# Two attention and mixture-of-experts layers on one core: the scatter of the rows ends two groups earlier, and first pieces of the expert stage and of the following attention half are moved ahead of what stood before them

## The chip, the cores and the metric

The kernel runs on one core of one Trainium2 chip. The metric is the device time of one execution in microseconds. Three runs of the kernel before gave a median of 1108.27 us.

## The reference, cut to what matters

The input is `x` of 8 x 512 x 128 in float32. Two layers follow each other. Each normalizes `x`, computes attention with 16 heads of 8 channels on it (causal in layer 0, full in layer 1), a mixture of eight experts beside it, and adds the product.

```python
xn = layernorm(x)
s = attention(xn)                                    # 16 heads, d = 8, softmax over 512 keys
g = silu(mixture(xn))                                # layer 0: best expert of 8, relu, own layer norm
x = x + s * g                                        # layer 1: best 2 of 8, gelu, plus a shared expert
# one expert: h = act(rows @ W1[e] + b1[e]); y = h @ W2[e] + b2[e]   (128 -> 512 -> 128)
```

## The kernel before, in words

Each layer (L = 0, 1) runs through projection and routing, the first half of the attention (`attention(0)`), the expert stage, and the second half of the attention (`attention(HALF)`). One batch of `x` has four groups `g` of four heads, so a half has 16 groups; they are counted through as t = 4b + g, t = 0 to 15 before the expert stage and t = 16 to 31 behind it. Nothing is scheduled by a planner. Each engine has its own list of instructions, written out by hand, and semaphores hold the engines together. The order in a list is therefore the order of its engine.

**A group of the attention.** For the group that is due, TensorE computes score tiles (L1075, into the three PSUM banks 0 to 2, one of 512 columns per step, 10 steps in layer 0 and 16 in layer 1), and ScalarE takes the exponential of each into `PT` (L836, counted by `exp_done`). For the group two ahead, TensorE computes a first pass of scores (`first_pass`, L1002, banks 3 to 5) from which VectorE takes row maxima (`row_max`, L1326, counted by `s_used`). The maxima are turned, split in two bf16 parts and written into rows of `Qs` by four small DMAs (`maxima`, L363). `weighted_v` (L1035, bank 6) multiplies `PT` by the values; some of its pieces belong to the group behind. At the end of a group ScalarE copies bank 6 (`o_copy`, L798), TensorE turns it (`o_T`, L1020, bank 7) and VectorE takes the reciprocals and, in layer 0, scales (`normalize`, L1341, L1346). In layer 0, GpSimd masks the blocks on the diagonal (`keep_causal`, L587, four times per group). `Qs` and `Ks` of the next batch are loaded by `load` (L343, four DMAs of 96 KB).

**Scatter.** `beside` spreads the indirect DMAs of GpSimd over the groups: `scatter` (L575) writes 128 rows each into the experts' order in `xs_d`, 32 of them in layer 0 and 64 in layer 1, evenly over the 16 groups of the first half. The expert stage waits until all have landed. `gather` brings the results back in the second half.

**The expert stage** works on units of 256 rows, 23 in layer 0 and 39 in layer 1, with two sets of buffers (`par` 0 and 1). For unit j TensorE does `turn` (L1142, two transposes of the rows `xe` into bank `par`), `up` (L1150, eight recorded matmuls into banks 2, 3 or 4, 5) and `down` (L1160, sixteen, bank 6 or 7). VectorE does `head` (L1417 in layer 0, L1420 in layer 1: bank to `xeT`), `bias1` (L1425: to `hb`, which is `PT[:, 0]`) and `bias2` (L1432: to `ye`). ScalarE does `hidden` (L866: `hb` to `hT`, which is `PT[:, 1]`, counted by `h_ready`). The order on TensorE is turn 0, turn 1, up 0, then in a loop turn 2, up 1, down 0, turn 3, up 2, down 1, and so on.

**SyncE's queue** issues every other DMA in written order: `feed_rows` (L392: `xe`), `feed_up` (L398: W1 and its bias), `feed_down` (L403: W2 and its bias), `drain` (L407). The first two feeds read the unit's expert number into a register ahead of their DMA. Around the first half's end the order is: four DMAs of `load(4, 2)`, which wait for the exponentials of t = 14; four of `maxima(4, 0)`; a wait for all scatters; rows, up and down of unit 0; rows, up and down of unit 1; four of `load(4, 3)`, which wait for the exponentials of t = 15; rows of unit 2, rows of unit 3, up of unit 2.

```python
pe.wait_ge(s["norm_done"], HALF * NG)     # TensorE, between attention(0) and the expert loop
turn(0, 0)
turn(1, 1)
up(0, 0)
```

In layer 1, VectorE and ScalarE compute the two softmax weights of the routing (`lg`, `small`, `wch`) between `attention(0)` and the first `head`. `keep_warm` (L970) are matmuls whose result nobody reads; they stand in the first group of the second half where the pieces of a group behind would be. Behind the last `down`, TensorE waits for `ye_ready` of the last unit before it starts the second half.

## Time and profile before

| what | us |
|---|---|
| median of three runs (1107.63 to 1110.02) | 1108.27 |
| the profiled execution, its own time | 1112.1 |
| its span in the trace | 1110.3 |
| first half of the attention, layer 0, from about / to | 107 / 232 |
| expert stage, layer 0 | 232 / 336 |
| second half, layer 0 | 336 / 460 |
| first half, layer 1 | 612 / 778 |
| expert stage, layer 1 | 778 / 937 |
| second half, layer 1 | 937 / 1103 |

All times of the trace count from the start of the span. PE is TensorE's matmuls, PEld its weight loads, DVE VectorE, ACT ScalarE, POOL GpSimd, SPq the instructions with which SyncE issues DMAs. [...] The last matmul of a chain is recorded with its modelled end, so a busy time can be a little longer than the engine was held.

### The profile page before, as it was taken

What the parts mean: (1) busy time and instruction counts of PE and PEld (TensorE: products, weight loads), DVE (VectorE), ACT (ScalarE), POOL (GpSimd) and SP (SyncE); (2) the same over time, 40 slices, a digit from 0 to 9 for tenths busy, and PEclk for the clock granted to TensorE, in tenths of its full rate; (3) what the DMA queues carried; (4) which work ended last, traced back from release to release, by engine and by line L of the source; (5) the groups of instructions that cost most, each with busy time, mean ns of one, the idle gap of its engine ahead of it and who ended that gap; (6) DMA issues with size and microseconds to landing.
All of it is one profiled execution on the core that took longest, in us unless ns stands there. A gap on an engine that the chain in (4) does not pass through costs nothing. (4 is left out here: it accounts for less than half of the span.)

```text
span 1110.3 us, 24239 instructions
## 1 busy us (share of the span) xinstructions
PE 1008.8 (91%) x7435; PEld 527.9 (48%) x7436; DVE 825.8 (74%) x2698; ACT 676.9 (61%) x1289; POOL 480.0 (43%) x629
## 2 busy tenths in 40 slices
PE   4979999969999999868988999999899999999996
PEld 2542333348884343445663222222798887222221
DVE  4757999945558999752257999999455445999993
ACT  3762777732227778635552888888222224888996
POOL 5886556520005776331137444443000001777990
PEclk9995999989999999989997899999999999999999
DMA  8491212138872221605351111222688885323102
GB/s 267 146 315 59 72 60 77 62 115 209 216 199 66 79 80 42 186 34 190 133 184 49 59 63 60 73 70 62 187 217 222 222 220 148 95 80 90 44 17 77
DMA packets 130663, 134.43 MB, mean 121 GB/s; under 512 B 17408, under 2 KB 97792, under 8 KB 130560
## 3 DMA queue, kind: packets, MB, share of 16 engines
q1 hardware_dynamic: 124416, 120.58, 37.4%
q0 software_dynamic: 6144, 12.60, 3.8%
q8 instruction: 50, 0.82, 0.3%
q14 instruction: 53, 0.43, 0.1%
HBM read 80.69 MB, written 49.81 MB: 118 GB/s over the span
## 5 line engine op out<-in xcount | busy, mean ns | idle before, releaser
L836 ACT ACTIVATE PT<-ps 128x512 f32<-128x512 f32 x832 | 449.5, 602 | 94.9 <-PE ps L1075 86.6
L1326 DVE CUSTOM_DVE_ANT_0 dump<-ps,zero 128x512 bf16<-128x512 f32 x512 | 322.4, 682 | 8.4 <-PE ps L1002 8.1
L1002 PE MATMUL ps<-Ks,Qs 48*128 48x512 bf16 (+3 forms) x1024 | 306.3, 362 | 7.9 <-DVE mx L1326 6.5
L1075 PE MATMUL ps<-Qs,Ks 50*128 50x512 bf16 (+3 forms) x1024 | 269.7, 347 | 20.3 <-ACT PT L836 15.2
L1035 PE MATMUL ps<-PT,Vs 128*32 128x512 f32 (+2 forms) x2560 | 240.5, 458 | 4.1 <-ACT PT L836 1.4
L1326 DVE CUSTOM_DVE_ANT_0 dump<-ps,cst 128x512 bf16<-128x512 f32 (+3 forms) x512 | 223.0, 483 | 18.8 <-PE ps L1002 14.3
L866 ACT ACTIVATE PT<-PT 128x1024 f32<-128x1024 f32 x62 | 65.6, 1057 | 186.3 <-DVE PT L1425 186.3
L1075 PEld LDWEIGHTS ps<-Qs,Ks 50*128 50x128 bf16 x1024 | 66.1, 95 | 231.1 <-ACT PT L836 178.4
L1425 DVE TENSOR_TENSOR PT<-ps,we 128x1024 f32<-128x1024 f32 x62 | 75.9, 1224 | 98.5 <-PE ps L1150 98.5
L623 POOL COPY Vs<-v_sb 128x128 f32<-128x128 f32 x64 | 18.8, 296 | 263.5 <-DMA ys_d<-ye 262.8
L1150 PE MATMUL ps<-xeT,we 128*128 128x256 f32 x496 | 123.3, 393 | 3.6 <-DVE xeT L1417 1.8
L1160 PE MATMUL ps<-we,PT 128*128 128x128 f32 x992 | 122.7, 276 | 2.5 <-ACT PT L866 1.8
L1160 PEld LDWEIGHTS ps<-we,PT 128*128 128x128 f32 x992 | 118.6, 191 | 11.3 <-issue 6.5
L587 POOL TENSOR_SCALAR_AFFINE_SELECT PT<-PT 128x512 f32<-128x512 f32 x128 | 82.0, 652 | 95.4 <-ACT PT L836 94.9
L1002 PEld LDWEIGHTS ps<-Ks,Qs 48*128 48x128 bf16 x1024 | 83.7, 94 | 82.8 <-DVE mx L1326 58.0
L575 POOL DMA_INDIRECT xs_d<-xs_sb,pos x96 | 94.6, 986 | 22.8 <-issue 22.8
L1150 PEld LDWEIGHTS ps<-xeT,we 128*128 128x128 f32 x496 | 92.0, 195 | 17.2 <-issue 3.7
L1035 PEld LDWEIGHTS ps<-PT,Vs 128*32 128x32 f32 x2560 | 53.6, 108 | 69.1 <-issue 44.0
L1326 DVE DVE_READ_ACCUMULATOR2_ANT mx<- 128x1 f32 x1024 | 81.4, 79 | 0.0
L663 POOL DMA_INDIRECT yg_sb<-ys_d,pos x64 | 61.1, 954 | 14.3 <-issue 13.3
L615 POOL TENSOR_TENSOR o_sb<-o_sb,rec 128x128 f32<-128x128 f32 x32 | 13.1, 409 | 104.4 <-ACT o_sb L805 104.2
L798 ACT COPY xT<-ps 128x512 f32<-128x512 f32 x64 | 37.5, 586 | 32.2 <-PE ps L1035 29.6
(177 smaller groups left out, 1067.0 us busy)
## 6 DMA issues: line engine op xcount, KB each, us to landing
we<-in_e_dram SPq DMA_DIRECT2D x62, 320.0 KB, 3.7
Qs<-qk_d SPq DMA_DIRECT2D x128, 96.0 KB
Ks<-qk_d SPq DMA_DIRECT2D x128, 96.0 KB
we<-in_e_dram SPq DMA_DIRECT2D x39, 258.0 KB, 2.8
xe<-xs_d SPq DMA_DIRECT2D x62, 128.0 KB, 3.1
ys_d<-ye SPq DMA_DIRECT2D x62, 128.0 KB, 3.5
xs_d<-zero SPq DMA_DIRECT2D x14, 512.0 KB, 6.6
qk_d<-PT SPq DMA_DIRECT2D x18, 384.0 KB, 3.3
```

What stands on the lines that cost most here:

```text
L575: pool.indirect_dma_start(xs_d[L], bass.IndirectOffsetOnAxis(ap=pos[:, n:n + 1], axis=0), xs_sb[:, n % NT, :], None).then_inc(s["scattered ...
L587: pool.affine_select(blocks, blocks, pattern=[[0, G], [1, P]], base=0, channel_multiplier=-1, compare_op=ALU.is_ge, fill=0.0).then_inc(s[" ...
L663: pool.indirect_dma_start(dst, None, ys_d[L], bass.IndirectOffsetOnAxis(ap=pos[:, n:n + 1], axis=0)).then_inc(s["gathered"], 16)
L836: act.activation(dst, src, ACT.Exp, scale=SCALE[L]).then_inc(s["exp_done"], 1)
L866: act.activation(hT[:, par].rearrange("p c t -> p (c t)"), hb[:, par].rearrange("p c t -> p (c t)"), ACT.Relu if L == 0 else ACT.Gelu).the ...
L1002: mm = pe.matmul(ps[:, bank, 0:keys], Qs[r, g, h % 2, qt * P:(qt + 1) * P], Ks[r, g, h % 2, 0:keys], start=True, stop=True)
L1035: mm = pe.matmul(ps[h * VW:(h + 1) * VW, 6, q0:q1], Vs[:, g, kt, h, :], weights(L, kt, h, q0, q1), start=(kt == 0 and q0 == 0), stop=(kt = ...
L1075: mm = pe.matmul(ps[:, bank, c0:c0 + 512 - q0], Ks[r, g, h % 2, kt * P:(kt + 1) * P], Qs[r, g, h % 2, q0:], start=True, stop=True, skip_gr ...
L1150: mm = pe.matmul(ps[:, 2 + 2 * par + c // 2, c % 2 * U:(c % 2 + 1) * U], we[:, par, W_1 + c * P:W_1 + (c + 1) * P], xeT[:, par, :], start= ...
L1160: mm = pe.matmul(ps[:, 6 + par, n * P:(n + 1) * P], hT[:, par, c, n * P:(n + 1) * P], we[:, par, W_2 + c * P:W_2 + (c + 1) * P], start=(c ...
L1326: dve.tensor_tensor_reduce(dump[:, n % 4, 0:N], ps[:, 3 + (at - 1) % 3, 0:N], extra, 1.0, -3.0e38, ALU.add, ALU.max, mx[:, g, h, qt:qt + 1 ...
L1425: dve.tensor_tensor(hb[:, par], ps[:, 2 + 2 * par:4 + 2 * par, :].rearrange("p a (c t) -> p (a c) t", c=2), we[:, par, W_B1:W_B1 + FC].uns ...
```

## The change

1. `beside` spreads the scatters over the first 14 groups (`SCATTER = 14`) instead of 16.
2. SyncE issues the feeds of units 0 and 1 (`first_feeds`) in the last group of the first half, behind `load(4, 2)` and ahead of `maxima(4, 0)`, with both downs behind both rows and ups.
3. TensorE does turn 0 and turn 1 (`first_turns`) ahead of the last piece of `weighted_v` in layer 0 and behind it in layer 1, and up 0 (`first_up`) ahead of the last `o_T`. The wait for `norm_done` moves to the first `down`.
4. VectorE does `head` 0 and 1 ahead of the last `normalize`.
5. The softmax weights of layer 1 move to the end of the expert stage: two subtractions on VectorE ahead of the second last `bias1`, two exponentials on ScalarE ahead of the last `hidden`, the rest on VectorE ahead of the last `bias2`.
6. Of the first group of the second half, three score tiles and three first passes (`EARLY = 3`) go ahead of the last `down`, and three row maxima ahead of the last `bias2`. ScalarE waits for its own last `hidden` before the exponentials; the wait for `ye_ready` moves behind step 0.

```diff
+SCATTER = 14
+EARLY = 3
@@ SyncE: attention and what follows it @@
                         for g in range(NG):
+                            if isinstance(b, int) and b == HALF - 1 and g == NG - 1:
+                                first_feeds()
                             if not (isinstance(b, int) and b == NB - 1):
                                 maxima(b + (g + 1) // NG, (g + 1) % NG)
...
-                for j in (0, 1):
-                    feed_rows(j, j)
-                    feed_up(j, j)
-                    feed_down(j, j)
+                def first_feeds():
+
+                    sp.wait_ge(s["routed"], 2)
+                    sp.wait_ge(s["scattered"], 16 * CHOICES[L] * NT)
+                    for j in (0, 1):
+                        feed_rows(j, j)
+                        feed_up(j, j)
+                    for j in (0, 1):
+                        feed_down(j, j)
+                maxima(0, 0)
+                attention(0)
                 load(HALF, NG - 1)
@@ GpSimd: beside @@
-                    if u < 0:
-                        at, n = t * slots + k, NG * HALF * slots
+                    if t < SCATTER:
+                        at, n = t * slots + k, SCATTER * slots
@@ ScalarE: layer 1, end of the expert stage @@
                 each(act, UNITS[L] // 2, step)
+                if L == 1:
+                    act.wait_ge(s["gate_exp"], 1)
+                    act.activation(lg[:, :, :], lg[:, :, :], ACT.Exp).then_inc(s["gate_exp"], 1)
+                    act.activation(small[:, 2, 0:NT], small[:, 2, 0:NT], ACT.Exp).then_inc(s["gate_exp"], 1)
                 hidden(UNITS[L] - 1, 0)
+                act.wait_ge(s["h_ready"], UNITS[L])
@@ TensorE: end of the first half, first group of the second @@
+                            early = EARLY if first and b0 else 0
+                            for i in range(n_steps):
+                                if i >= early:
+                                    scores(b, g, i)
...
+                                        if n >= early:
+                                            first_pass(b + (g + 2) // NG, (g + 2) % NG, n)
+                                if early and i == 1:
+
+                                    pe.wait_ge(s["ye_ready"], UNITS[L])
...
+                    for done, pieces in pending[:-1]:
+                        weighted_v(b, NG - 1, done, pieces)
+                    if L == 0 and not b0:
+                        first_turns()
+                    weighted_v(b, NG - 1, *pending[-1])
+                    if not b0:
+                        if L == 1:
+                            first_turns()
+                        first_up()
...
+                def first_turns():
+
+                    pe.wait_ge(s["exp_done"], n_steps * NG * HALF)
+                    turn(0, 0)
+                    turn(1, 1)
+
+                def first_up():
+
+                    pe.wait_ge(s["s_used"], n_items * (NG * HALF + 2))
+                    up(0, 0)
@@ TensorE: expert stage @@
-                pe.wait_ge(s["norm_done"], HALF * NG)
-                turn(0, 0)
-                turn(1, 1)
-                up(0, 0)
...
                     up(jj * 2 + 1, 1)
+                    if isinstance(jj, int) and jj == 0:
+                        pe.wait_ge(s["norm_done"], HALF * NG)
                     down(jj * 2, 0)
...
                 up(n, 0)
+                scores(HALF, 0, 0)
                 down(n - 1, 1)
+                pe.wait_ge(s["hb_ready"], n + 1)
+                for i in range(1, EARLY):
+                    scores(HALF, 0, i)
+                for i in range(EARLY):
+                    first_pass(HALF, 2, i)
                 down(n, 0)
-                pe.wait_ge(s["ye_ready"], UNITS[L])
                 attention(HALF)
@@ VectorE @@
+                    if not b0:
+                        head(0, 0)
+                        head(1, 1)
                     normalize(b0 + HALF - 1, NG - 1)
...
+                if L == 1:
+                    dve.wait_ge(s["gate_exp"], 3)
+                    chain(dve.tensor_reduce(small[:, 3, 0:NT], lg[:, :, :], AX.X, ALU.add))
+                    chain(dve.reciprocal(wch[:, 0, :], small[:, 3, 0:NT]))
+                    chain(dve.tensor_tensor(wch[:, 1, :], small[:, 2, 0:NT], wch[:, 0, :], ALU.mult))
+                for i in range(EARLY):
+                    row_max(HALF, 2, i)
                 bias2(n, 0)
```

## Rows read from the trace of the kernel before

**Rows 1.** The page, share of the span by engine, and two DMA issues.

```profile
PE 1008.8 (91%) x7435; PEld 527.9 (48%) x7436; DVE 825.8 (74%) x2698; ACT 676.9 (61%) x1289; POOL 480.0 (43%) x629
...
xe<-xs_d SPq DMA_DIRECT2D x62, 128.0 KB, 3.1
```

**Rows 2.** Stretches: start:end, length, busy of each engine, PEclk, DMA share, GB/s.

```profile
231.90:236.00 4.10, 0.66 (x4) 0.43 (x5) 0.55 (x2) 0.59 (x1) 0.45 (x1) 1.00 0.16 48
236.00:240.63 4.63, 1.13 (x4) 0.74 (x5) 0.54 (x1) 0.00 (x0) 0.00 (x0) 0.50 0.80 213
240.63:244.30 3.67, 3.63 (x9) 2.37 (x8) 0.55 (x2) 0.00 (x0) 0.00 (x0) 0.50 0.91 268
...
948.00:1080.00 132.00, 124.51 (x885) 35.05 (x881) 132.00 (x437) 119.56 (x252) 112.59 (x130) 1.00 0.24 67
```

**Rows 3.** Timeline of PE, layer 0, into the expert stage: start, length, what.

```profile
230.68 1.22 PE L1035 MATMUL ps<-PT,Vs 128*32 128x128 f32 x24 [0.87 <-POOL PT L587]
...
236.01 0.66 PE L1142 MATMUL ps<-cst,xe 128*128 128x128 f32 x2 [2.75 <-DMA xe<-xs_d]
...
240.63 3.62 PE L1150 MATMUL ps<-xeT,we 128*128 128x256 f32 x8
...
247.43 1.95 PE L1160 MATMUL ps<-we,PT 128*128 128x128 f32 x16
```

**Rows 4.** Timeline of SyncE's queue, layer 0, the same end.

```profile
222.32 0.89 SPq L343 DMA_DIRECT2D Ks<-qk_d  x2
224.30 1.32 SPq L363 DMA_DIRECT2D Qs<-mhi  x2
225.67 1.31 SPq L363 DMA_DIRECT2D Qs<-mlo  x2
233.69 0.40 SPq L392 DMA_DIRECT2D xe<-xs_d  x1
...
239.38 0.90 SPq L343 DMA_DIRECT2D Qs<-qk_d  x2
```

**Rows 5.** Timeline of POOL, layer 0, group t = 14.

```profile
220.31 0.64 POOL L587 TENSOR_SCALAR_AFFINE_SELECT PT<-PT 128x512 f32<-128x512 f32 x1 [2.79 <-ACT PT L836]
221.10 1.00 POOL L575 DMA_INDIRECT xs_d<-xs_sb,pos  x1 [0.16 <-issue]
222.12 1.23 POOL L587 TENSOR_SCALAR_AFFINE_SELECT PT<-PT 128x512 f32<-128x512 f32 x2
```

**Rows 6.** Timeline, layer 1, into the expert stage: SyncE's queue and PE.

```profile
767.75 0.91 SPq L343 DMA_DIRECT2D Ks<-qk_d  x2
773.83 0.40 SPq L392 DMA_DIRECT2D xe<-xs_d  x1
777.27 1.06 PE L1035 MATMUL ps<-PT,Vs 128*32 128x512 f32 x8 [0.68 <-ACT PT L836]
...
780.01 0.90 SPq L343 DMA_DIRECT2D Qs<-qk_d  x2
...
782.55 3.47 PE L1150 MATMUL ps<-xeT,we 128*128 128x256 f32 x8 [1.54 <-DVE xeT L1420]
...
788.42 2.05 PE L1160 MATMUL ps<-we,PT 128*128 128x128 f32 x16 [0.46 <-ACT PT L866]
```

**Rows 7.** Timeline of ACT and DVE, layer 1, out of the expert stage.

```profile
929.10 1.06 ACT L866 ACTIVATE PT<-PT 128x1024 f32<-128x1024 f32 x1 [2.59 <-DVE PT L1425]
933.01 1.06 ACT L866 ACTIVATE PT<-PT 128x1024 f32<-128x1024 f32 x1 [2.85 <-DVE PT L1425]
934.08 1.28 ACT L836 ACT_TABLE_LOAD   x1
936.21 0.42 DVE L1432 TENSOR_TENSOR ye<-ps,we 128x256 f32<-128x256 f32 x1 [2.25 <-PE ps L1160]
937.19 0.69 DVE L1326 CUSTOM_DVE_ANT_0 dump<-ps,zero 128x512 bf16<-128x512 f32 x1 [0.56 <-PE ps L1002]
```

**Rows 8.** Timeline of PE, layer 0, out of the expert stage.

```profile
335.58 0.39 PE L1075 MATMUL ps<-Qs,Ks 50*128 50x512 bf16 x1 [0.52 <-DVE ye L1432]
```

## What was predicted, and how the numbers were worked out

> **What bounds the kernel now.** I read the page first, then the stretches around the two places where a half of the attention hands over to the expert stage, then TensorE's timeline there beside SyncE's queue, and last the two places where the expert stage hands back. The page says that TensorE is busy for 91% of the span [rows 1], so there is some 100 us without it in all, much of it small. The stretches show where a lump lies. In layer 0 the last piece of `weighted_v` ends at 230.68 + 1.22 = 231.90, and the next work that repeats, down 0, starts at 247.43 [rows 3]. In between TensorE does one `o_T`, three turns and two ups. [...] What it waits for is the queue: rows of unit 0 are issued at 233.69, behind the landing of the last scatter, and TensorE's turn begins at 236.01, 2.32 us later [rows 3, 4]. In layer 1 the same hand-over is shorter, since the rows are issued at 773.83, while the attention still runs: from 778.33 to down 0 at 788.42, with up 0 at the low clock again, 3.47 us [rows 6]. In the second half of layer 1 VectorE is busy for 132.00 of 132.00 us, so whatever delays its list there is paid in full [rows 2].
>
> **Into the expert stage, layer 0.** What sets the new time is SyncE's queue, all of whose items are in the rows. `load(4, 2)` ends at 222.32 + 0.89 = 223.21. It is followed by the six feeds, which take 239.38 - 233.69 = 5.69 us with their register reads (the same six, in another order), and these are now past `maxima(4, 0)`, 224.30 to 226.98, 2.68 us, which comes behind them, and then `load(4, 3)`, twice 0.90 and gaps, 1.86 us [rows 4]. 223.21 + 5.69 + 2.68 + 1.86 and some 0.15 for gaps gives 233.6 for the rows of unit 2. The scatters are over two groups, over 15 us, before 223, so the wait for them costs nothing. With the median landing of 3.1 us [rows 1] turn 2 starts at 236.7. Nothing that TensorE has before it comes later. A scatter of 1.00 us stands ahead of the last masks in these groups [rows 5] and is gone in t = 15, so that the last `weighted_v` ends near 230.7. With two turns (0.4), up 0 (half of 3.62 at the full clock, 1.8) and `o_T` (0.4) TensorE is through at 233.4. The ups of units 0 and 1 have their weights by then, issued by 227. The bias and the relu of unit 0 take 2.4 us (from 782.55 + 3.47 to 788.42 in layer 1 [rows 6]) and end ahead of up 1. So: turn 2 at 236.7, up 1 from 236.9 for 1.75, down 0 at 238.7 instead of 247.43, a gain of 8.7 us at the full clock.
>
> The clock is the doubtful part. TensorE stands still from 233.4 to 236.7, 3.3 us. In the trace it was granted full speed through 236.00 and half from there, after 4.1 us with 0.66 us of work [rows 2]; in layer 1 it fell as up 0 began, after 4.2 us that held an `o_T` and two turns [rows 6]. The stop expected here is shorter but holds no work at all. I take the nearest row, the fall, and price it as up 0 of layer 1: 3.47 us at the low clock for work of half that, 1.75 us lost. Layer 0 then gives 7.0. Both ends stay for the range. If the landing takes the 2.32 us of the first rows instead of 3.1, 0.8 more is gained; at 3.4 us, 0.3 less.
>
> The maxima that are moved back by 4.7 us are needed only by score tiles behind the expert stage, 100 us later, and `load(4, 3)` by first passes still later. Nobody else waits in that queue.
>
> **Into the expert stage, layer 1.** The same sum: 767.75 + 0.91 = 768.66, feeds 780.01 - 773.83 = 6.18, maxima 2.68, load 1.86, gaps 0.1: rows of unit 2 at 779.5, landed at 782.6, up 1 from 782.8 to 784.6 [rows 1, 4, 6]. Beside it runs the chain of unit 0. `weighted_v` ends at 777.27 + 1.06 = 778.33; turns, head and up 0 at the full clock end near 781.0; then the 2.4 us of bias and gelu, and the load of the gelu table, 1.28 us like the other one [rows 7], which was hidden beside up 0 and now stands between `o_take` and the gelu: 784.6. The two meet, down 0 starts at 784.7 instead of 788.42. That is 3.7 us. TensorE stands still for 1.3 us only, so I expect the full clock.
>
> Moving the softmax weights takes their work (two exponentials, five VectorE operations) out of this hand-over; they ran beside other waits, so they are not a term of their own.
>
> **Out of the expert stage, layer 0.** Now TensorE waits for `ye_ready` for 0.52 us and starts the score tiles at 335.58 [rows 8]. The wait stays. [...] I count the tiles, 0.7 us, with 0 to 1.0 as bounds.
>
> **Out of the expert stage, layer 1.** Here the moved softmax costs. ScalarE ends its second last gelu at 930.16 and starts the last at 933.01 [rows 7]. Between them it now has to load the exponential's table, do two small exponentials (256 and 32 elements per partition against 1024 in 1.06 us: 0.7 us for both, an estimate), and load gelu's again: 1.28 + 0.7 + 1.28 = 3.26 us, to 933.4. The last gelu is 0.4 us late, and so is the last down. VectorE gets three row maxima of 0.61 (from 0.69 recorded, overlapping [rows 7]) and three small chained operations, some 1.1 us, ahead of the last `bias2`, 3 us in a gap of 2.25 [rows 7] that the late down widens by 0.5. `ye_ready` comes near 937.7 instead of 936.63. TensorE then does a `keep_warm` and the fourth tile and pass, and VectorE is at its fourth row maximum at 939.3. Before it was there at 937.19 + 3 x 0.61 = 939.0. VectorE sets the pace of this half [rows 2], so I book a loss of 0.3 us; bounds are a gain of 0.5 (if the chained operations fit) and a loss of 1.0.
>
> [...]
>
> **Scatters.** In layer 0, 32 in 56 slots instead of 64 put at most one in a slot; in layer 1, 64 in 14 groups put four or five in one. GpSimd stands idle for 2.79 us in a group of layer 0 [rows 5], and an extra scatter is 1.1 us in two groups of seven. I book nothing.
>
> **The sum.** 7.0 + 0.7 + 3.7 - 0.3 = 11.1 us. The profiled execution took 1112.1 us (span 1110.3), so it would take 1101.0. That execution lies 3.8 us above the median of the runs; taken from the median, 1108.27 - 11.1 = 1097.2 us.
>
> **The rivals.**
>
> *The clock holds in layer 0.* For it: the stop is 3.3 us, the two that ended in a fall were 4.1 and 4.2 us long. Against it: those held work, this one doesn't. It gives 1.75 us more, 1095.4.
>
> *A table switch holds ScalarE for longer than the load's 1.28 us.* With as much again for each: the first gelu of layer 1 is 1.2 us later, and down 0 with it; the last one 2 x 1.3 = 2.6 us later, of which some 2 us reach VectorE. 3.2 us in all, 1100.4. For it: three switches now stand between two pieces of work that wait for each other. Against: nothing in the rows shows a gap.
>
> *The stall moves on to the next transfer.* Rows of unit 2 are late in both layers already in my sum; if the weights of unit 2, issued only after bias 0 and 3 to 4 us in flight, come after down 0 as well, each layer loses another 1 to 1.5 us: 1099.7. Against: down 0 and down 1 stand around it, 1.8 us each.
>
> *Slower: the denser scatters hold the masks.* Place: the fourth mask of a group in layer 0 when the third slot has a scatter, 8 of 14 groups. GpSimd ends it at 223.35 [rows 5] without one, about 224.5 with one; TensorE wants it some 2 us after 223.35. It decides if that slack is not there: the slower side of 1108.27 needs 11.1 us over 8 groups, 1.4 us in each, more than the scatter itself takes, so the delay would have to be passed on from group to group. At 1.6 us each, 12.8 us are lost and the result is 1110.0. Idle time of 2.79 us in every group speaks against it.
>
> *The change does nothing.* That would need the queue to be no nearer; the queue's order is written by hand, so this has hardly a chance.
>
> **How the numbers follow.** Forecast 0.45; the clock holds 0.30; table switches 0.09; next transfer 0.10; slower 0.03; nothing 0.03. The range takes the first four and their bounds: down to 1095.4 - 0.8 - 0.3 = 1094.3, up to 1100.4, rounded to 1100.5. About 0.2%, 2.2 us, is what a measurement of this kernel can tell from no change. Faster by more than that: 0.95. Within: 0.02, from the unlikely cases. Slower: 0.03.
>
> **What would show each step.** Rows of unit 2 issued near 233.6 and 779.5; down 0 of layer 0 at 238.7 (full clock) or 240.5 (PEclk 0.50 in the stretch behind 236.7); down 0 of layer 1 at 784.7 minus the gain of layer 0; the whole expert stage as long as before behind its first down. At the end of layer 1's stage: three table loads of 1.28 us, last gelu about 3.3 us behind the end of the one before, fourth row maximum 0.3 us later against the last-but-one gelu than before. The prediction is wrong if idle time of TensorE on GpSimd's masks appears in the first 14 groups, if activations start more than 1.3 us behind a table load's start with their input ready, or if the steady units take longer than 3.8 us each.

## The result, and the profile after

The change made the kernel faster, by less than predicted: median 1101.74 us (1094.48 to 1112.12, 19 runs) against 1108.27 (1101.27 to 1121.14, 19 runs beside it). The ratio is 0.9932 with a 95% interval of [0.9904, 0.996]. The median lies 4.5 us above the predicted 1097.2 and 1.2 us outside the range. The ratios in this document leave out the slowest runs of each kernel, while medians and means take all runs, so the two can differ by a few tenths of a per cent.

The profiled execution of the kernel after took 1096.49 us (span 1094.7), at the low end of its runs; that of before took 1112.1. The difference of the two profiles, 15.6 us, is therefore more than the change gives. The profiles are good for the stages, not for the total.

The page of the kernel after: TensorE's share and the landing of the rows are as in [rows 1].

```profile
PE 1001.8 (92%) x7435; PEld 523.4 (48%) x7436; DVE 825.0 (75%) x2698; ACT 679.4 (62%) x1291; POOL 481.2 (44%) x629
...
xe<-xs_d SPq DMA_DIRECT2D x62, 128.0 KB, 3.1
```

SyncE's queue into the expert stage of layer 0, which answers to [rows 4]:

```profile
220.06 0.89 SPq L345 DMA_DIRECT2D Ks<-qk_d  x2
221.06 0.39 SPq L391 DMA_DIRECT2D xe<-xs_d  x1
...
227.52 1.42 SPq L365 DMA_DIRECT2D Qs<-mhi  x2
...
232.22 0.94 SPq L391 DMA_DIRECT2D xe<-xs_d  x2
```

The first rows leave 0.11 us behind `load(4, 2)`. The scatters hold nothing back. From the end of that load to the rows of unit 2 it is 11.27 us; the prediction had 10.4. The six feeds take 6.42 us (221.06 to 227.48), against 5.69 in the sum. Against that, the rows have landed 2.50 us behind their issue (232.22 to 234.72), where the sum took 3.1. TensorE over the same stretch answers to [rows 3]:

```profile
227.91 0.66 PE L1140 MATMUL ps<-cst,xe 128*128 128x128 f32 x4
228.49 0.64 PE L1039 MATMUL ps<-PT,Vs 128*32 128x256 f32 x8
229.06 1.99 PE L1148 MATMUL ps<-xeT,we 128*128 128x256 f32 x8
230.89 0.60 PE L1024 MATMUL ps<-cst,xT 128*128 128x128 f32 x4
234.72 0.44 PE L1140 MATMUL ps<-cst,xe 128*128 128x128 f32 x2 [3.23 <-DMA xe<-xs_d]
234.99 1.89 PE L1148 MATMUL ps<-xeT,we 128*128 128x256 f32 x8
236.72 1.95 PE L1158 MATMUL ps<-we,PT 128*128 128x128 f32 x16
```

The turns, the last `weighted_v`, up 0 and `o_T` follow each other without a gap. From start to start the two turns take 0.58 us and up 0 1.83, and `o_T` is recorded with 0.60, where the sum took 0.4, 1.8 and 0.4. Then TensorE stands still for 3.23 us until the rows of unit 2 have landed. In this execution the clock stays up: up 1 takes 1.89 us. Down 0 comes 15.77 us behind the load's end (220.95); before it was 24.22 (223.21 to 247.43, [rows 3, 4]).

TensorE in layer 1, against [rows 6]; under it SyncE's issue of the rows of unit 2 there:

```profile
764.97 1.06 PE L1039 MATMUL ps<-PT,Vs 128*32 128x512 f32 x8 [0.68 <-ACT PT L842]
...
769.62 0.44 PE L1140 MATMUL ps<-cst,xe 128*128 128x128 f32 x2 [0.25 <-DMA xe<-xs_d]
769.89 1.89 PE L1148 MATMUL ps<-xeT,we 128*128 128x256 f32 x8
772.43 2.02 PE L1158 MATMUL ps<-we,PT 128*128 128x128 f32 x16 [0.64 <-issue]
```

```profile
767.14 0.94 SPq L391 DMA_DIRECT2D xe<-xs_d  x2
```

From the start of the last `weighted_v` to down 0 it is 7.46 us here, 11.15 before (777.27 to 788.42). That is 3.69 us, against 3.7 predicted.

ScalarE at the end of the expert stage of layer 1, against [rows 7]:

```profile
912.65 1.06 ACT L865 ACTIVATE PT<-PT 128x1024 f32<-128x1024 f32 x1 [2.77 <-DVE PT L1451]
913.73 1.28 ACT L874 ACT_TABLE_LOAD   x1
915.02 0.42 ACT L874 ACTIVATE lg<-lg 128x256 f32<-128x256 f32 x1
915.35 0.21 ACT L875 ACTIVATE small<-small 128x32 f32<-128x32 f32 x1
915.58 1.28 ACT L865 ACT_TABLE_LOAD   x1
916.87 1.06 ACT L865 ACTIVATE PT<-PT 128x1024 f32<-128x1024 f32 x1
917.94 1.28 ACT L842 ACT_TABLE_LOAD   x1
```

Two loads and two small exponentials take 3.16 us between the two gelus, against 3.26 in the prediction. The large exponential and the gelu start 0.01 us behind the end of their loads, with their inputs ready. VectorE beside it:

```profile
915.03 1.23 DVE L1451 TENSOR_TENSOR PT<-ps,we 128x1024 f32<-128x1024 f32 x1 [1.43 <-PE ps L1148]
...
917.34 0.42 DVE L1458 TENSOR_TENSOR ye<-ps,we 128x256 f32<-128x256 f32 x1 [1.08 <-PE ps L1158]
...
920.57 0.42 DVE L1458 TENSOR_TENSOR ye<-ps,we 128x256 f32<-128x256 f32 x1
922.56 0.69 DVE L1358 CUSTOM_DVE_ANT_0 dump<-ps,zero 128x512 bf16<-128x512 f32 x1 [1.57 <-PE ps L1006]
```

The last `bias2` starts at 920.57 directly behind the third early row maximum. The three small operations ahead of the maxima take 1.05 us (917.68 to 918.73) and the three maxima 1.84 (918.73 to 920.57, 0.61 each), against 1.1 and 0.61 each in the prediction. VectorE is then idle for 1.57 us until the next first pass. From the start of the second last gelu to the fourth row maximum it is 9.91 us, before 9.94 (929.10 to 939.04, the maximum that follows 937.19 by three).

TensorE at the end of the expert stage of layer 0, against [rows 8]. The wait for `ye_ready` is still 0.52 us, now behind three tiles:

```profile
325.17 0.70 PE L974 MATMUL ps<-rope,cst 128*128 128x256 f32 x2 [0.52 <-DVE ye L1458]
...
326.13 0.38 PE L1073 MATMUL ps<-Qs,Ks 50*128 50x512 bf16 x1
```

So most steps are where the prediction put them. What needs an explanation is why the total came out 4.5 us above it.

### The profile page after: what moved, and what is told of

It is laid out like the page before. It is cut to its first block, busy times and chain, and to the rows that moved or that the text cites. A ratio compares the mean times of both kernels' runs of the same rounds, so it can differ in the third digit from the quotient of the medians.

```text
span 1094.7 us, 24243 instructions
## 1 busy us (share of the span) xinstructions
PE 1001.8 (92%) x7435; PEld 523.4 (48%) x7436; DVE 825.0 (75%) x2698; ACT 679.4 (62%) x1291; POOL 481.2 (44%) x629
## 4 chain that ended last, share of the span: by engine, by line
PE 27%; POOL 10%; DVE 9%; issue 3%; ACT 2%; SPq 2%; DMA 2%; ACTq 0%; DVEq 0%
DVE dump L1358 7%; PE ps L1158 7%; PE ps L1148 6%; PE ps L1039 4%; PE ps L1073 3%; POOL yg_sb L669 3%; POOL xs_sb L669 3%; PE ps L931 2%; ACT PT L842 2%; PE ps L942 2%; PE ps L1006 2%; SPq L345 1%; POOL yg_sb L655 1%; POOL yg_sb L657 1%; PE ps L1140 1%
## 5 line engine op out<-in xcount | busy, mean ns | idle before, releaser
L1148 PE MATMUL ps<-xeT,we 128*128 128x256 f32 x496 | 119.7, 384 | 2.5 <-DVE xeT L1443 1.8
L1148 PEld LDWEIGHTS ps<-xeT,we 128*128 128x128 f32 x496 | 89.2, 190 | 15.3 <-issue 4.4
```

The lines of the kernel that those rows point to most:

```text
L1148: mm = pe.matmul(ps[:, 2 + 2 * par + c // 2, c % 2 * U:(c % 2 + 1) * U], we[:, par, W_1 + c * P:W_1 + (c + 1) * P], xeT[:, par, :], start= ...
```

## The experiments

The open questions were: is the total missed because of the base, the sum, or the clock; which part gives the gain; and is the hand-over of layer 0 limited by the queue. Each experiment has 12 runs (the change without part 1 has nine), with the kernel before beside them on the same chip. "Mean" is over all runs, with its standard error. The experiments ran on six chips, so many of the differences of means below are between two chips; the six sets of the kernel before that stood beside them have means from 1110.5 to 1112.0 us.

| kernel | median | mean | ratio to before [95%] |
|---|---|---|---|
| before, 171 runs beside the experiments | 1111.4 | 1111.3 ± 0.4 | |
| after, 31 runs | 1101.7 | 1102.5 ± 1.0 | |
| before, again | 1108.67 | 1110.4 ± 1.7 | 0.9975 [0.9933, 1.0017] |
| after, again | 1101.82 | 1102.6 ± 1.5 | 0.9937 [0.9891, 0.9983] |
| after + filler in the stop | 1100.47 | 1101.1 ± 1.4 | 0.9932 [0.989, 0.9974] |
| after + rows of 2, 3 first | 1098.64 | 1099.7 ± 1.3 | 0.99 [0.9854, 0.9945] |
| before, WARM 13 | 1110.28 | 1111.1 ± 1.3 | 1.0009 [0.9973, 1.0044] |
| before + part 1, WARM 13 | 1103.01 | 1103.8 ± 0.8 | 0.9937 [0.9906, 0.9969] |
| after, WARM 13 | 1100.58 | 1101.0 ± 1.6 | 0.9912 [0.9871, 0.9953] |
| after + rows first, WARM 13 | 1101.7 | 1101.9 ± 1.2 | 0.9902 [0.9867, 0.9937] |
| before, clock held | 1114.37 | 1114.5 ± 0.7 | 1.0036 [1.0002, 1.0071] |
| before + part 1, clock held | 1108.55 | 1108.5 ± 0.7 | 0.9974 [0.9951, 0.9998] |
| after, clock held | 1103.11 | 1103.8 ± 0.6 | 0.9949 [0.9923, 0.9975] |
| after - part 1, clock held | 1116.99 | 1118.1 ± 0.7 | 1.006 [1.0031, 1.0089] |
| after - part 5, clock held | 1104.8 | 1105.6 ± 0.7 | 0.9964 [0.9936, 0.9993] |
| after - part 6, clock held | 1104.08 | 1104.2 ± 0.5 | 0.9936 [0.9912, 0.9959] |
| after + filler, clock held | 1102.79 | 1103.6 ± 0.7 | 0.9953 [0.9927, 0.9978] |
| after + rows first, clock held | 1104.49 | 1105.7 ± 0.7 | 0.9972 [0.9939, 1.0006] |
| after + rows and W1 first, held | 1109.33 | 1110.0 ± 0.5 | 1.0001 [0.9971, 1.0031] |
| after + rows and W1 first | 1109.34 | 1107.8 ± 1.6 | 0.9967 [0.9926, 1.0009] |

**Both kernels again.** No edit.

> The kernel before, unchanged, once more, for its own traces and the granted clock of each run. Theory G (the hand-overs gained what their timelines show, 12.5 us, and some of it goes back as low clock elsewhere): the runs vary by some 5 us with their mean granted clock, along a line of about 0.8 us per 0.001, the same line as the changed kernel's but some 8 us higher. Rival S (the measured 6.5 to 7.5 us is chance in runs that vary by 5 us each): mean clock of before about 0.957, changed 0.965, difference of the medians 10 us or more when more runs are counted.

> The changed kernel, unchanged, once more. Theory G: about 7 us faster than before again; its profile has one or more low-clock stretches that the first profile of it had not, at the hand-over of layer 0 above all, where TensorE stands still for 3.2 us. Rival S: 10 to 12 us faster, and the low stretches the same as in the first profile.

Runs of one and the same kernel spread over 18 to 21 us, with a standard deviation of 5.2 us before and 5.3 after. A fit over all runs of all kernels puts nearly all of it on the mean granted clock: 0.77 us for each 0.001 of clock, with 1.2 us left over. By that line, an estimate, one us at 0.50 takes 0.5/1108 = 0.00045 off the mean clock and costs 0.35 us. On that line the change lies 7.4 us under the kernel before at the same clock. The change again is 7.8 ± 2.2 us faster than before again, which fits both theories; in its profile the clock does fall at layer 0's hand-over, which theory G expected. The profiles show where the clock differs. These are stretches at the start of layer 0's attention (columns as in [rows 2]) of before again, after, and after again, in that order:

```profile
94.00:108.00 14.00, 13.85 (x64) 4.77 (x62) 10.52 (x46) 5.03 (x10) 6.64 (x16) 0.50 0.01 2
108.00:122.00 14.00, 13.78 (x96) 4.62 (x98) 8.83 (x43) 6.93 (x14) 6.75 (x10) 0.50 0.14 43
```

```profile
94.00:108.00 14.00, 13.63 (x67) 4.82 (x65) 10.34 (x49) 5.68 (x11) 7.09 (x14) 0.50 0.02 4
108.00:122.00 14.00, 13.47 (x146) 5.07 (x142) 11.82 (x55) 9.57 (x19) 8.16 (x13) 0.91 0.23 76
```

```profile
94.00:108.00 14.00, 13.47 (x67) 4.78 (x67) 10.57 (x48) 5.52 (x11) 6.76 (x15) 0.54 0.01 2
108.00:122.00 14.00, 13.49 (x159) 5.30 (x158) 13.12 (x63) 10.44 (x22) 9.06 (x14) 1.00 0.25 80
```

The PEclk column, the granted clock as a share of full speed, says it: 0.50 throughout both stretches in the first, then 1.00 as early as the second stretch in the last. The low clock begins in every plain profile near 80 us, where TensorE has stood still for 6 us (the next row, of the kernel after), and ends between 107 and 138 us, at another place in each execution. No instruction that the change moves has run by then.

```profile
80.10 0.37 PE L979 MATMUL ps<-ohb,upb 128*128 128x256 bf16 x1 [5.96 <-DVEq L1345]
```

**The clock in layer 0's hand-over.** Three 512-column matmuls behind the last `o_T` of layer 0's first half.

```diff
+                    if L == 0 and not b0:
+                        for k in range(3):
+                            keep_warm(512)
```

> The changed kernel plus three matmuls of 512 columns that nobody reads (0.9 us each) behind the last o_T of layer 0's first half, in the 3.2 us in which TensorE waits for the rows of unit 2. If that stop costs the clock in some executions (Theory G, at layer 0's hand-over), this is 0.5 to 1.7 us faster than the changed kernel and the clock is never low between up 0 and down 0. If it does not, same time.

In the traces one such matmul takes 0.9 us: the seven with `WARM = 7` take 6.25 us in the kernel after, 0.89 each (first row below), and the three added here 2.74 us, 0.91 each (second row; each is recorded as two). Behind them TensorE still waits 0.82 us for the rows of unit 2:

```profile
67.89 6.25 PE L985 MATMUL ps<-rope,cst 128*128 128x512 f32 x14
```

```profile
240.99 2.74 PE L974 MATMUL ps<-rope,cst 128*128 128x512 f32 x6
244.55 0.44 PE L1143 MATMUL ps<-cst,xe 128*128 128x128 f32 x2 [0.82 <-DMA xe<-xs_d]
244.82 1.89 PE L1151 MATMUL ps<-xeT,we 128*128 128x256 f32 x8
```

The total can't be read: its standard error is 1.4 us. In the profile the clock stays up, and down 0 comes 8.15 us behind the last `weighted_v`, against 8.79 in "after, again", whose clock fell. The clock also stays up without a filler in the first profile (7.97 us). In "after, again" the fall makes up 1 take 3.40 us against 1.89 here. TensorE of "after, again":

```profile
233.13 0.65 PE L1140 MATMUL ps<-cst,xe 128*128 128x128 f32 x2 [2.37 <-DMA xe<-xs_d]
233.57 3.40 PE L1148 MATMUL ps<-xeT,we 128*128 128x256 f32 x8
```

**The queue.** Rows of units 2 and 3 directly behind `first_feeds`.

```diff
                                 first_feeds()
+                                feed_rows(2, 0)
+                                feed_rows(3, 1)
...
                 load(HALF, NG - 1)
-                feed_rows(2, 0)
-                feed_rows(3, 1)
```

> The changed kernel with the rows of units 2 and 3 issued ahead of maxima(4, 0) and load(4, 3). If SyncE's queue sets turn 2, as my sum has it, turn 2 of layer 0 starts within 0.3 us of the last o_T instead of 3.2 us behind it, down 0 comes 2.5 to 3.2 us earlier, down 0 of layer 1 0 to 0.7 us earlier (there gelu's table bounds), 3 to 4 us in all. If something else held TensorE there, no change.

Down 0 of layer 0 is 5.68 us behind the last `weighted_v`, as the theory of the queue has it. But from down 0 to the second last relu of that layer it is 82.86 us, against 80.18 after. What was won is given back inside the stage; the runs with the clock held, below, show by what.

**Six more warm matmuls.** To lead TensorE over the 6 us stop behind them, in the kernel before, the change, and the change with the rows first.

```diff
-WARM = 7
+WARM = 13
```

> The kernel before with 13 instead of 7 matmuls that nobody reads (WARM) ahead of layer 0's routing counts, so that TensorE is busy through the 5.97 us in which it stood still ahead of the first passes. Theory I (the spread of the runs and the missing part of the gain are one low-clock stretch that begins at that stop and lasts anything up to 60 us): it is gone or short, the runs spread by under 2 us instead of 5, and the median falls by about 0.35 us per low us, 10 us or more. Rival: the first passes cannot hold the clock themselves, and the stretch stays.

> The changed kernel with WARM = 13. Theory I: 12 to 13 us faster than b_warm, with both spreads small, since nothing of the hand-overs' gain can be lost in the first stretch. Rival (the change costs time elsewhere that the profiles hide): 7 to 9 us faster than b_warm.

> The changed kernel with the rows of units 2 and 3 ahead of maxima(4, 0) and load(4, 3), WARM = 13. In the first run down 0 of layer 0 came 1.0 us behind the end of up 1 with no stop ahead of turn 2, so 2.5 to 3 us are gained in layer 0 and 0 to 0.7 in layer 1: 2 to 4 us faster than a_warm.

The same in the kernel before with part 1 of the change alone:

```diff
+SCATTER = 14
...
-                    if u < 0:
-                        at, n = t * slots + k, NG * HALF * slots
+                    if t < SCATTER:
+                        at, n = t * slots + k, SCATTER * slots
...
-                    elif u < GATHER[L]:
+                    elif 0 <= u < GATHER[L]:
```

> b_warm with part 1 of the change alone, SCATTER = 14: 32 scatters of layer 0 and 64 of layer 1 in 14 groups. My prediction: no cost of the denser scatters, and in layer 0 the last masks 1.1 us earlier: 0 to 1.1 us faster than b_warm. Rival (masks held): slower, up to 1.1 us per group with a scatter in the third slot, 9 us.

The theory that this stop makes the low stretch falls: the clock now holds to about 90 us and then falls all the same, in the first passes (in the change with the rows first it falls near 83 us), and the standard deviation is still 4.3 to 5.5 us in three of the four kernels (2.7 in the fourth). The pair before and after gives 10.2 ± 2.0 us (means), where 12 to 13 were expected. With the rows first the mean is 0.9 ± 2.0 us higher; 2 to 4 us less were expected. Part 1 alone gives 7.3 ± 1.5, though it was booked at nothing.

**The clock held.** Beside `WARM = 13`, a `keep_warm(256)` behind each of the 32 opening first passes of layer 0. These matmuls cost time of their own (0.63 us each from start to the next start in the profile of the kernel before with this edit, 83.70 to 84.33 for one), so only kernels that all have them are compared with each other.

```diff
                             pe.matmul(ps[:, 6 - 4 * (other // 2), :], Qs[r, g, 0, 0:P], ...)
+                            keep_warm(256)
```

> The kernel before with WARM = 13 and, behind each of the 32 first passes that open layer 0's attention, one more matmul of 256 columns in float32 that nobody reads. In b_warm TensorE entered these passes at the full clock and lost it some 10 us later, while it waited for row maxima. Theory J (TensorE does too little in the first passes to keep its clock, and the low stretch that begins there makes the runs spread): the clock stays at 1.00 from 70 us on, the runs spread by under 2 us, the median falls to 1100 or below. Rival: the low stretch begins there all the same, spread 4 to 5 us.

> The changed kernel with the same two additions. Theory J: spread under 2 us and 12 to 13 us faster than b_hold, which is what the four hand-overs add up to in the profiles (8.4, 0.4, 3.7 and 0.0 us), 1 to 2 us less where the clock falls ahead of turn 2. If the change costs something that these do not show: 7 to 9 us.

The same two stretches of the kernel before with this edit:

```profile
94.00:108.00 14.00, 14.00 (x61) 5.89 (x59) 7.44 (x33) 0.25 (x1) 5.42 (x15) 1.00 0.01 2
108.00:122.00 14.00, 13.56 (x93) 5.38 (x92) 10.43 (x48) 6.66 (x13) 3.44 (x5) 1.00 0.04 11
```

The stretch is gone, and with it the spread: the standard deviation falls from 5 us to 2.5 before and 1.9 after. So this stretch makes up most of what makes runs differ. The expected fall of the kernel before to 1100 us or below does not come, since the added matmuls cost more than they save (1114.5 against 1111.3). Between the two kernels there are now **10.7 ± 0.9 us** by the means and 11.3 by the medians. The sum had 11.1, and the expectation ahead of this run 12 to 13.

Where they lie, from the profiles of this group, whose two main ones stand at their kernels' means (1114.55 and 1103.77 us). Times in us; "last `weighted_v`" is, from here on, the start of its last recorded matmul:

| stage | before | + part 1 | after | - part 1 | - part 6 | - part 5 |
|---|---|---|---|---|---|---|
| L0, first row maximum to down 0 | 172.97 | 166.81 | 166.10 | 176.27 | 166.15 | 166.14 |
| L0, down 0 to second last relu | 81.80 | 80.94 | 80.64 | 80.60 | 80.88 | 80.54 |
| L1, last `weighted_v` to down 0 | 9.27 | 11.48 | 7.15 | 10.79 | 6.99 | 8.87 |
| L1, down 0 to second last gelu | 140.43 | 139.52 | 139.93 | 139.56 | 139.87 | 139.76 |
| L1, second last gelu to last `weighted_v` | 172.31 | 172.34 | 173.35 | 172.68 | 173.64 | 172.75 |

Not in the table: from the second last relu to layer 1's last `weighted_v` ahead of the expert stage both kernels take the same 444.52 us, and the first row maximum of layer 0 comes at 82.85 us before and at 81.69 after. That last 1.2 us lies ahead of everything that the change moves. The same step stands in most profiles (82.4 to 83.3 us in the six of the kernel before and of part 1 alone, 80.9 to 82.1 in twelve of the other fourteen); where it comes from is open.

**Part 1 alone and the change without it.** The first has the diff of `beside` above; the second sets `SCATTER = 16` in the kernel after.

> The kernel before with the clock held in layer 0's first half (as in the run that did this to the kernel before: 1114.4) and part 1 of the change alone: scatters end in group 14. The prediction booked the scatters at nothing by themselves, but its own reading also says that in layer 0 the rows of unit 0 are issued behind the landing of the last scatter. Theory A (the scatter gates the feeds of layer 0 in the kernel before): with the scatters two groups earlier the feeds of unit 0 follow directly behind the maxima, some 4 us earlier, so this part alone gives 3.5 to 4.5 us: 1110.2. Layer 1 is unchanged. Theory B (scatters count for nothing until the feeds are moved too): 1114.4.

> The change with the clock held as above (1103.1 to 1103.8) and part 1 undone: scatters spread over 16 groups again, so that the feeds, now ahead of the maxima and of the second load in SyncE's queue, wait for the last scatter and hold these behind them. Theory A: in layer 0 the feeds come where they came before, near the end of the attention; down 0 of layer 0 is back near the kernel before or later, 6 to 7 us lost, in layer 1 up to 2 us: 1110 to 1112. Theory B (the order of the queue is what counts, the landing of the last scatter is early enough): within 2 us of the change, 1105.

Theory A is right in its direction both times and too small both times (1110.2 and 1110 to 1112 were expected). Part 1 alone gives 6.0 ± 1.0 us. In its profile the way to down 0 of layer 0 is 6.2 us shorter, the units of the two layers are 0.9 us shorter each, and layer 1's hand-over is 2.2 us longer, because the clock fell there (0.50 from 778.5 to 785) and did not in "before, clock held". SyncE's queue of "before, clock held" and under it that with part 1:

```profile
234.71 1.31 SPq L363 DMA_DIRECT2D Qs<-mlo  x2
242.72 0.40 SPq L392 DMA_DIRECT2D xe<-xs_d  x1
```

```profile
234.31 1.31 SPq L364 DMA_DIRECT2D Qs<-mlo  x2
235.74 0.40 SPq L393 DMA_DIRECT2D xe<-xs_d  x1
```

The queue had waited 6.7 us for the last scatter to land; now the rows follow the maxima at once. Without part 1, the change as a whole is slower than the kernel before (1118.1 against 1114.5). The turns stand ahead of the last `weighted_v` and hold it, and so down 0 of layer 0 comes 10.2 us later than with the full change; the hand-over of layer 1 is 3.6 us longer, again with a fall of the clock. Parts 2, 3 and 4 have not been taken apart from each other. TensorE, after without part 1:

```profile
239.65 0.64 PE L1039 MATMUL ps<-PT,Vs 128*32 128x128 f32 x16 [0.87 <-POOL PT L593]
244.85 0.66 PE L1140 MATMUL ps<-cst,xe 128*128 128x128 f32 x2 [4.56 <-DMA xe<-xs_d]
247.25 0.69 PE L1140 MATMUL ps<-cst,xe 128*128 128x128 f32 x2 [1.74 <-DMA xe<-xs_d]
247.87 1.08 PE L1039 MATMUL ps<-PT,Vs 128*32 128x256 f32 x8
```

**Part 5 undone.** The softmax weights go back behind `attention(0)`, on ScalarE as here and on VectorE likewise.

```diff
                 attention(0)
+                if L == 1:
+                    act.wait_ge(s["gate_exp"], 1)
+                    act.activation(lg[:, :, :], lg[:, :, :], ACT.Exp).then_inc(s["gate_exp"], 1)
...
                 each(act, UNITS[L] // 2, step)
-                if L == 1:
...
                 hidden(UNITS[L] - 1, 0)
```

> a_hold without part 5: the softmax weights of layer 1 stand behind the first half's attention again, ahead of the first bias on VectorE and the first gelu on ScalarE. By my sum the last gelu then starts 0.6 us after the one before it ends as in the kernel before (3.9 us between starts instead of 4.2), the fourth row maximum of the second half comes 0.5 to 1.0 us earlier against it; and down 0 comes later by the 1.9 us of the chain, if VectorE has no room for it between o_T and bias 0: together 0.5 to 1.5 us slower than a_hold. [...]

1.8 ± 0.9 us slower. The softmax chain runs on VectorE and ScalarE from 776.46 to 778.74, directly ahead of bias 0, 2.28 us where the expectation had 1.9. Down 0 of layer 1 comes 1.7 us later (8.87 against 7.15), and the end of the stage with the second half is 0.6 us shorter (172.75 against 173.35). The prediction had held the softmax to be no term at the entry; it is one, now that the other waits are gone.

**Part 6 undone.**

```diff
-EARLY = 3
+EARLY = 0
@@ TensorE: end of the expert stage @@
-                scores(HALF, 0, 0)
...
                 down(n, 0)
+                pe.wait_ge(s["ye_ready"], UNITS[L])
                 attention(HALF)
```

> The change with the clock held as above (1103.1 to 1103.8) and part 6 undone on TensorE: no score tile and no first pass ahead of the last down, and the wait for ye_ready ahead of the second half. The prediction has 0.7 us for it in layer 0; in layer 1 it keeps the loss from the softmax work from growing. If that holds: 1.0 to 2.0 us slower, 1105. If the early tiles hide nothing: no difference.

0.4 ± 0.8 us slower, so no gain of the early tiles can be measured. In layer 0 the way from the second last relu to the fourth score tile is 0.15 us longer without them (9.38 against 9.23). In layer 1 the way to the eighth row maximum, from the second last gelu, is 1.0 us longer without them (13.62 against 12.65), but the rest of the half is 0.7 us shorter (160.02 against 160.70). With them VectorE waits once more for ScalarE's `mhi` in the second half of layer 1, 0.7 us here and 0.9 us in the kernel after:

```profile
1049.26 0.28 DVE L1364 TENSOR_TENSOR mlo<-ps,mhi 16x128 bf16<-16x128 f32 x1 [0.90 <-ACT mhi L799]
```

The wait is absent from the profiles of the kernel before, from the change without part 6, and from the change without part 1, whose way from the gelu to the end is 0.7 us shorter than the change's (172.68 against 173.35). Why it arises is open.

**The filler again, clock held.** The three matmuls of the diff above.

> The change with the clock held in layer 0's first half, and three matmuls of 512 columns behind the last o_T of that half, in the stop ahead of turn 2 in which the clock fell (down 0 came 8.9 us behind the last weighted_v, against 8.0 where the clock stayed up). If the fall is worth the 1.75 us of the prediction: 1101.9. If it is worth 0.9 as the profiles show: 1102.8. If the clock falls all the same: 1103.5.

TensorE behind the last `o_T` of layer 0's first half:

```profile
240.73 2.74 PE L974 MATMUL ps<-rope,cst 128*128 128x512 f32 x6
243.30 0.38 PE L1143 MATMUL ps<-cst,xe 128*128 128x128 f32 x2
243.52 1.89 PE L1151 MATMUL ps<-xeT,we 128*128 128x256 f32 x8
```

Up 1 takes 1.89 us, against 3.28 in "after, clock held", and the hand-over 7.10 against 8.88: 1.78 us, of which up 1 itself is 1.39; the turn ahead of it, 0.22 us from start to start at the full clock against 0.48 at the low one, and its landing are the rest. The total says 0.2 ± 0.9. In the profile 1.5 us are lost again between the second last relu and layer 1's last `weighted_v` ahead of its expert stage (446.01 against 444.52); in that stretch, near 480 us, the clock of that execution stayed low for 10 us against 7. Whether that follows from the filler is open.

**The queue again, clock held.** First the rows of units 2 and 3, as above.

> a_hold with the rows of units 2 and 3 issued ahead of maxima(4, 0) and load(4, 3). In layer 0 of a_hold TensorE stood still for 2.5 to 3.2 us ahead of turn 2; that goes, and 1 us of it is kept by the wait for the first relu. Expected: 1.5 to 2.5 us faster than a_hold (1103.8 mean), up to 1.7 more in executions in which the clock fell there; layer 1 0.3. If the rows ahead of the maxima delay something that I do not see (the maxima of t = 16, load(4, 3)), same or slower.

TensorE with the rows first, and under it VectorE's `head` of unit 2:

```profile
241.02 0.38 PE L1140 MATMUL ps<-cst,xe 128*128 128x128 f32 x2
...
248.19 2.00 PE L1148 MATMUL ps<-xeT,we 128*128 128x256 f32 x8 [1.82 <-DVE xeT L1444]
```

```profile
247.59 0.54 DVE L1444 TENSOR_SCALAR xeT<-ps,we 128x256 f32<-128x256 f32 x1 [3.19 <-DMA we<-in_e_dram]
```

Turn 2 (241.02) has no wait left. But VectorE's `head` of unit 2 waits 3.19 us for W1 of unit 2, issued at 244.70 behind the maxima and the load, 2.89 us ahead of that `head` (in the kernel before, W1 of a unit landed 2.5 to 4.1 us behind its issue, median 2.8, and W2 3.1 to 5.0, median 3.7). This is the third rival, the stall that moves on to the next transfer. In the profiles layer 0's hand-over gains 3.2 us (8.88 to 5.68) and its units lose 2.7 (80.64 to 83.34); in layer 1, where the hand-over gains only 0.2 (7.15 to 6.99), the units lose 1.4 (139.93 to 141.31). So W1 of unit 2 goes ahead too, with the clock held and without:

```diff
                                 feed_rows(3, 1)
+                                feed_up(2, 0)
...
                 load(HALF, NG - 1)
-                feed_up(2, 0)
```

> The change with the clock held in layer 0's first half, rows of units 2 and 3 issued directly behind the first feeds (as in the run that took 1104.5) and W1 of unit 2 as well. It needs the bias of unit 0 done, which ended 1.7 us before the issue in that run's layer 0, and about 3 us before it in layer 1. Theory A (the stall has moved on to that transfer): up 2 comes 1.7 us earlier in layer 0 and 1.5 to 2 us earlier in layer 1: 1101.2 to 1101.5, 1.5 to 2 us ahead of the change with the clock held (1103.1). Theory B (it moves on once more, to W2 or to the next rows): within 1 us of 1104.5.

> The same order of the queue in the plain change, whose runs spread over 15 us with the low clock at the start of the attention: if theory A holds, 1.5 to 3 us under the change's 1101.7, that is 1099 to 1100, which the spread would hardly tell from it.

Theory A falls, and the result lies outside theory B too: 4.2 ± 0.8 us slower than with the rows alone, and 6.2 ± 0.7 slower than the change. W1 of unit 2 does come earlier. But it waits for the bias of unit 0, and with it the maxima and the load, which had filled that time, move into the steady units. The rows of unit 4 and W1 of unit 3 leave only at 248.89 and 250.29. SyncE's queue, and under it VectorE's `head` of unit 3:

```profile
248.89 0.42 SPq L394 DMA_DIRECT2D xe<-xs_d  x1
250.29 0.37 SPq L400 DMA_DIRECT2D we<-in_e_dram  x1
```

```profile
253.11 0.54 DVE L1444 TENSOR_SCALAR xeT<-ps,we 128x256 f32<-128x256 f32 x1 [2.63 <-DMA we<-in_e_dram]
```

The units of layer 0 take 85.80 us instead of 80.64, those of layer 1 143.96 instead of 139.93. In both layers the clock also fell for 3.4 us in these first units (near 254 and 790 us). In the plain kernel the rows alone had the lowest mean, 1099.7 ± 1.3 against 1102.5 ± 1.0, but with the clock held they are 1.9 ± 0.9 slower. No order of the queue tried here is shown to beat the change's own.

## Why the prediction was right or wrong

**The base: wrong, and this is the step that failed.** The sum was first made against the profiled execution, 1101.0 us, and then moved by 3.8 us because the median of three runs was 1108.27: "taken from the median, 1108.27 - 11.1 = 1097.2 us". Three runs within 2.4 us of each other looked like a firm base. Over the 171 runs the kernel before has a mean of 1111.3 us with a standard deviation of 5.2, and the median of three such runs has an uncertainty of some 3.5 us. From 1111.3, the same sum gives 1100.2, inside the stated range; from the profile it gave 1101.0; measured were 1101.74. So the base accounts for 3.0 of the 4.5 us. The 19 runs beside the result alone do not show this: their median is 1108.27 once more and their mean 1109.1 ± 1.2, and against them the gain is 6.5 us. That the base was low rests on the later runs, on six chips. The range had no term for this at all. It took in only the bounds of the steps, so it was too narrow at its upper end.

**The sum: near in size, and partly by luck.** 11.1 predicted, 10.7 ± 0.9 where the first low stretch is held off, 10.2 ± 2.0 in the pair with `WARM = 13`, 8.8 ± 1.1 between the means of all plain runs. The medians of the first comparison give 6.5. The plain pair is 1.9 ± 1.4 us under the pair with the clock held. Whether the change itself makes the first low stretch longer, or this is chance, is open. In the pair with the clock held, the places that the sum has as terms give 6.87 + 0.00 + 2.12 - 1.04 = 7.95 us of the 10.78 between the two spans. The rest lies where the sum has nothing: 1.16 us ahead of the first row maximum, 1.16 in the units of layer 0 and 0.50 in those of layer 1. So 10.7 beside 11.1 does not confirm the terms one by one.

**Layer 0, entry: 7.0 predicted, 6.9 measured** (172.97 to 166.10, clock held; 6.4 of it behind the last `weighted_v`, 15.28 to 8.88), and in the first pair of profiles 7.9 at a clock that stayed up (15.91 to 7.97 us from the last `weighted_v` to down 0), against 8.7 for that case. The clock was predicted to fall with the stop of TensorE, and it falls in four of six profiles in which this hand-over is the change's own (after again; and with the clock held in the attention: the change, that without part 5, that without part 6). It holds in the profiled run of the result and in the change with `WARM = 13`, so the rival in which the clock holds is true of some executions. The price came out too, 1.75 predicted and 1.78 measured with the filler, but only 1.39 of it is up 1, which the prediction had priced.

**Scatters: booked at nothing, and wrongly told.** The sum itself used that the wait for the scatters is gone before 223 us, so its total doesn't suffer. But the text gave the gain to the order of the queue. Part 1 carries 6.0 of the 10.7 us by itself, and without it parts 2 to 6 together cost 3.6 ± 1.0 us. The rival of denser scatters that hold the masks is not seen: layer 0's first half up to the last `weighted_v` is 157.22 us with the change and 157.70 before.

**Layer 1, entry: 3.7 predicted, 3.69 in the profiles.** That this equals the sum is partly the clock's doing. Before, up 0 ran at the low clock in the profiled execution [rows 6] and not in "before, clock held", where the hand-over is 9.27 us instead of 10.68; there the gain is 2.1. The clock is low at this place in three of the six profiles of kernels that lack parts 2 to 6. Down 0 is set by the chain of unit 0, as predicted, with 0.64 us of waiting.

**Layer 0, exit: 0.7 predicted, nothing measured.** The 0.7 us was the author's estimate for three score tiles, and no run shows it as time gained. In the profile of the kernel after, the first tile takes 0.31 us of TensorE's list (319.71 to 320.02), and the other two with the three first passes 0.59 (322.01 to 322.60). From the last `bias1` to the fourth score tile the first pair of profiles has 6.32 us after and 6.69 before. But the way from the second last relu to that tile is 9.23 against 9.20 us, and with the clock held the longer way, into layer 1, is 444.52 us in both kernels.

**Layer 1, exit: -0.3 predicted with bounds of +0.5 and -1.0; measured -1.0** over the end of the stage and the second half together (172.31 to 173.35). With the clock held the fourth row maximum comes 0.3 us later against the second last gelu (10.00 against 9.67), which is the predicted loss; the other 0.7 us is the wait for `mhi` behind it, which the sum does not have.

**Table switches.** The rival with chance 0.09 falls: the activations behind the first two loads start within 0.01 us of the load's end. The load takes 1.28 us, and in these rows, where the gelu's input was ready 0.6 us ahead (its bias ended at 915.03 + 1.23 = 916.26), nothing more of a switch shows.

**The next transfer.** In the change as it is, this rival stays a rival. It decides as soon as the rows come early enough.

## What to carry to other kernels

Before a sum is subtracted from a measured time, find out how wide single runs spread and what makes them spread; a median of three runs can be off by a third of the effect, as here, and the profiled execution is one draw of the same spread. To size a change of 1%, first hold off the thing that varies (here a stretch of low clock far from the change) in both kernels. When a wait sits in an in-order queue, ask which of two edits removes it, the earlier producer or the new order: here the change without the earlier producer was slower than the kernel before. And when a measured total agrees with a sum, compare stage by stage as well: here a good part of the agreement came from stages that the sum did not name.

## What the runs showed of the hardware

- One 0.50 stretch of TensorE's clock, which began near 80 us and lasted between 27 and 58 us in the profiles of kernels with `WARM = 7`, goes with most of the 18 to 21 us by which one kernel's runs differ. In the windows at 0.50 shown above TensorE was recorded as busy for 13.6 to 13.9 of 14 us, in first passes that wait for VectorE in between. With six more warm matmuls ahead and `keep_warm` matmuls between these passes, the clock stayed at 1.00 there.
- The same stop behind `o_T` ended in a lower clock in four executions (2.37 to 2.63 us long) and not in two others (2.90 and 3.23 us). So the length of the stop alone did not decide it.
- A table load of 1.28 us on ScalarE was followed after 0.01 us by an activation whose input was ready.
